# Attention load queues and tail order, and the order of the delta rows and gates

## The diff under test

The loads of the attention are split: five (two weight blocks, identity, query and key-value weights, a bias) go first on the SP queue, ahead of the first rows of x, and are counted by `loaded`; the nine others are issued by ScalarE's queue and counted by `rest_loaded`. In the tail (step 17, `TAIL`) VectorE places group 5 and chooses group 6 ahead of the result of the last pair, and places group 6 right behind the moments of group 7; TensorE's rank products and GpSimd's first half scatter of group 5 move to match. In the delta attention `state_rows` of group 0 is made at the end of the preceding period, behind `triangle_out` and ahead of the last state update; the gates are split in two, the first part ahead of `clipped`; two steps of the substitution come before `clipped` of group 2; GpSimd's residual add is moved behind `factors`; and TensorE makes gram 1 ahead of `state_predicted` of group 2.

```diff
@@ -188,7 +188,7 @@
         ps_up = [ps_qkv[0][:, 0:512], ps_qkv[0][:, 512:1024]]; ps_dn = [ps_oT[:], ps_o[:]]
 
         scattered = [m.sem(f"scattered{b}") for b in range(XB)]; padded = m.sem("padded"); added = [m.sem(f"added{b}") for b in range(2)]
-        loaded = m.sem("loaded"); x_loaded = [m.sem(f"x_loaded{i}") for i in range(4)]; edges = [m.sem(f"edges{i}") for i in range(B)]
+        loaded = m.sem("loaded"); rest_loaded = m.sem("rest_loaded"); x_loaded = [m.sem(f"x_loaded{i}") for i in range(4)]; edges = [m.sem(f"edges{i}") for i in range(B)]
         bias_made = m.sem("bias_made"); wpn_psum = m.sem("wpn_psum"); wpn_ready = m.sem("wpn_ready"); wc_psum = m.sem("wc_psum"); wc_ready = m.sem("wc_ready")
         var_ready = m.sem("var_ready"); rstd_ready = m.sem("rstd_ready"); z_ready = m.sem("z_ready"); zT_psum = m.sem("zT_psum"); zT_ready = m.sem("zT_ready")
         qkv_psum = m.sem("qkv_psum"); qkv_ready = m.sem("qkv_ready"); scored = m.sem("scored"); exp_ready = m.sem("exp_ready"); av_ready = m.sem("av_ready")
@@ -203,13 +203,14 @@
         down_psum = m.sem("down_psum"); ye_ready = m.sem("ye_ready")
         raw_loaded = [m.sem(f"raw_loaded{i}") for i in range(2)]; w_read = m.sem("w_read"); w_rounded = m.sem("w_rounded"); wT_psum = m.sem("wT_psum"); wT_ready = m.sem("wT_ready")
         consts["stale"] = m.sems[-32:]
-        LOADS = 14
+        LOADS, REST = 5, 9
         MADE = 7
         in_rows = x_in.rearrange("b (p j) d -> b p j d", j=TB)
         acc_rows = acc[0:T, :].rearrange("(b p j) d -> b p j d", p=P, j=TB)
         tiles_of = lambda n: [(2 * (n % NP2) + 1 + u) % TB for u in range(2)]
         x_of = lambda n, j: x[:, ((n // NP2) * TB + j) % XT, :]
         STEPS = range(-3, 2 * GROUPS + 7)
+        TAIL = 2 * GROUPS + 1
         here = lambda n: 0 <= n < NPAIR
         part_of = lambda s, lag: (s - lag) // 2 if (s - lag) % 2 == 0 and 0 <= (s - lag) // 2 < GROUPS else None
         block = stack.enter_context(nc.Block())
@@ -227,15 +228,12 @@
                 at = (2 * s) % XT
                 sp.dma_start(x[:, at:at + 2, :], in_rows[b, :, 2 * r:2 * r + 2, :]).then_inc(x_loaded[s % 4], 16)
 
+            for dst, src in ((wp, wa["WpT"].rearrange("(k p) n -> p k n", p=P)), (ident[:], consts["ident"]),
+                             (win[:, :, 0:D], wa["WqT"].rearrange("(k p) n -> p k n", p=P)), (win[:, :, D:C3], wa["WkvT"].rearrange("(k p) n -> p k n", p=P)),
+                             (bp[:], wa["bp"])):
+                sp.dma_start(dst, src).then_inc(loaded, 16)
             for s in range(4):
                 load_x(s)
-            for dst, src in ((ident[:], consts["ident"]), (mhalf[:], consts["mhalf"]), (wp, wa["WpT"].rearrange("(k p) n -> p k n", p=P)),
-                             (win[:, :, 0:D], wa["WqT"].rearrange("(k p) n -> p k n", p=P)), (win[:, :, D:C3], wa["WkvT"].rearrange("(k p) n -> p k n", p=P)),
-                             (bp[:], wa["bp"]), (braw[:, 0:D], wa["bq"].partition_broadcast(P)), (braw[:, D:2 * D], wa["bk"].partition_broadcast(P)),
-                             (braw[:, 2 * D:C3], wa["bv"].partition_broadcast(P)), (bo[:], wa["bo"].partition_broadcast(P)),
-                             (wo[:], wa["WoT"].rearrange("(k p) n -> p k n", p=P)), (iota[:], consts["iota8"].partition_broadcast(P)),
-                             (rw[:], w["router_w"].rearrange("(k p) n -> p k n", p=P)), (rb[:], w["router_b"].partition_broadcast(P))):
-                sp.dma_start(dst, src).then_inc(loaded, 16)
             sp.wait_ge(made, MADE)
             sp.wait_ge(made_dve, 2)
             sp.dma_start(slots[DUMP:DUMP + P, :], pad[:]).then_inc(cleared, 16)
@@ -320,7 +318,7 @@
             nc.gpsimd.iota(base[:], [[REGION, E]], base=0, channel_multiplier=0, allow_small_or_imprecise_dtypes=True).then_inc(made, 1)
             nc.gpsimd.iota(step[:], [[P, T // P]], base=0, channel_multiplier=0, allow_small_or_imprecise_dtypes=True).then_inc(made, 1)
             nc.gpsimd.iota(pad[:, D:D + 1].bitcast(U32), [[0, 1]], base=T, channel_multiplier=1).then_inc(made, 1)
-            pool.wait_ge(loaded, 16 * LOADS)
+            pool.wait_ge(rest_loaded, 16 * REST)
 
             def roots(s):
                 need(pool, var_ready, s + 1)
@@ -356,7 +354,9 @@
             for s in STEPS:
                 if here(s - 1):
                     residual(s - 1)
-                if part_of(s, 8) is not None:
+                if s == TAIL:
+                    scatter(GROUPS - 3, 0)
+                if part_of(s, 8) is not None and s != TAIL + 1:
                     scatter(part_of(s, 8), 0)
                 if here(s + 3):
                     roots(s + 3)
@@ -413,6 +413,7 @@
                     need(dve, wc_psum, k + 1)
                     nc.vector.tensor_copy(wc[:, k, :], ps_qkv[k][:, 0:C3]).then_inc(wc_ready, 1)
                 need(dve, wc_psum, KD + 1)
+                dve.wait_ge(rest_loaded, 16 * REST)
                 tt(bias[:], ps_qkv[0][:, 0:C3], braw, ALU.add).then_inc(wc_ready, 1)
                 need(dve, wc_ready, KD + 1)
 
@@ -528,16 +529,21 @@
                     scores(s - 1)
                 if s >= 0 and here(s + 3):
                     moments(s + 3)
-                if part_of(s, 6) is not None:
+                if part_of(s, 6) is not None and s != TAIL + 1:
                     choose(part_of(s, 6))
                 if here(s - 1):
                     weigh(s - 1)
+                if s == TAIL:
+                    place(GROUPS - 3)
+                    choose(GROUPS - 2)
                 if here(s - 2):
                     result(s - 2)
-                if part_of(s, 7) is not None:
+                if part_of(s, 7) is not None and s not in (TAIL, TAIL + 2):
                     place(part_of(s, 7))
                 if part_of(s, 3) is not None:
                     moments2(part_of(s, 3))
+                if s == TAIL:
+                    place(GROUPS - 2)
 
             dve.wait_ge(count_psum, 1)
             c.link(nc.vector.tensor_copy(cnt[:], ps_cnt))
@@ -608,6 +614,12 @@
 
         @block.scalar
         def _(act):
+            for dst, src in ((mhalf[:], consts["mhalf"]), (braw[:, 0:D], wa["bq"].partition_broadcast(P)), (braw[:, D:2 * D], wa["bk"].partition_broadcast(P)),
+                             (braw[:, 2 * D:C3], wa["bv"].partition_broadcast(P)), (bo[:], wa["bo"].partition_broadcast(P)),
+                             (wo[:], wa["WoT"].rearrange("(k p) n -> p k n", p=P)), (iota[:], consts["iota8"].partition_broadcast(P)),
+                             (rw[:], w["router_w"].rearrange("(k p) n -> p k n", p=P)), (rb[:], w["router_b"].partition_broadcast(P))):
+                act.dma_start(dst, src).then_inc(rest_loaded, 16)
+
             def normalised(s):
                 par = s % 2
                 need(act, rstd_ready, s + 1)
@@ -767,7 +779,7 @@
                 need(pe, z2_ready, 2 * ST * g + 2 * half + 2)
                 if half == 0:
                     need(pe, shifted, g)
-                    need(pe, idx_ready, g - 1)
+                    need(pe, idx_ready, g - 1 if g < GROUPS - 1 else g)
                 else:
                     need(pe, zT2_ready, 2 * g + 1)
                 for k in range(KD):
@@ -785,18 +797,21 @@
             def ranks(g):
                 b = g % 2
                 need(pe, hot_ready, g + 1)
-                need(pe, shifted, min(g + 2, GROUPS))
+                need(pe, shifted, g + 2 if g < GROUPS - 2 else g + 1)
                 mm(ps_k, tri[:], hsum[:, b].rearrange("p s e -> p (s e)"), start=True, stop=False)
                 mm(ps_k, ones[:], before[:, b, 0:ST, :].rearrange("p s e -> p (s e)"), start=False, stop=True).then_inc(rank_psum, 1)
 
             joined_weights()
+            pe.wait_ge(rest_loaded, 16 * REST)
             for s in STEPS:
                 if here(s + 1):
                     products(s + 1, 0)
-                if part_of(s, 7) is not None:
-                    ranks(part_of(s, 7))
+                    if part_of(s, 7) is not None:
+                        ranks(part_of(s, 7))
                 if here(s - 2):
                     turned_out(s - 2)
+                if not here(s + 1) and part_of(s, 7) is not None and s != TAIL + 2:
+                    ranks(part_of(s, 7))
                 if part_of(s, 4) is not None:
                     turned_rows(part_of(s, 4), 0)
                 if here(s + 1):
@@ -805,6 +820,8 @@
                     projected(s - 2)
                 if part_of(s, 4) is not None:
                     turned_rows(part_of(s, 4), 1)
+                if s == TAIL:
+                    ranks(GROUPS - 2)
                 if here(s + 2):
                     turned(s + 2)
                 if part_of(s, 4) is not None:
@@ -1114,11 +1131,13 @@
             def norms(n):
                 need(pool, var_ready, n * 2 + 1)
                 nc.gpsimd.tensor_tensor(rstd[:, 0:1], ve[:, 0:1], mhalf[:], ALU.pow).then_inc(rstd_ready, 1)
+                need(pool, var_ready, n * 2 + 2)
```

(26 more changed lines are left out.)

## What the kernel has to compute

```python
# layer 0: neighbours only
idx = jnp.stack([(i - 1) % s, i, (i + 1) % s], axis=1)
attn = jax.nn.softmax(jnp.einsum('bshd,bsnhd->bshn', q, k[:, idx]), axis=-1)
out = jnp.einsum('bshn,bsnhd->bshd', attn, v[:, idx]).reshape(b, s, d) @ Wo.T + bo
# layer 0, feed-forward: the two best of 8 experts
top_w, top_idx = jax.lax.top_k(softmax(x_flat @ router_w + router_b), 2)
output = output + comb[:, e:e + 1] * (gelu(x_flat @ expert_up[e].T) @ expert_down[e].T)
# layer 1: two coupled states, one step per row
r = clip(v_t - S^T kn, -1, 1)
S = a_t * S;  S = S + b_t * kn (v_t - kn S);   o = S^T q_t
R = aR_t * R; R = R + g_t * kn (r - kn R);     o = o + R^T q_t
```

## Where the time went without the edit

| | |
|---|---|
| time, median of 3 runs | 3460.13 us (3457.66 to 3465.66) |
| the profiled execution's own time | 3470.97 us |
| its span | 3469.2 us |
| TensorE busy (matmul) | 3172.4 us, 91% |
| VectorE busy | 2475.7 us, 71% |
| ScalarE busy | 1446.3 us, 42% |
| GpSimd busy | 898.0 us, 26% |
| chain that ended last, by engine | PE 36%, DVE 32%, issue 6% |
| DVE L1291 and L1290 in that chain (the substitution) | 8% and 8% |

### One profiled run, no edit

The page is one execution under the profiler, slowest core; times in us unless marked ns, Lnnn a source line. Parts: engine busy times, 40 slices in busy tenths (PEclk is TensorE's granted clock), DMA queues, the critical chain, the costliest instruction groups (busy, mean ns, idle before and its releaser), DMA issues.

```text
span 3469.2 us, 145126 instructions
## 1 busy us (share of the span) xinstructions
PE 3172.4 (91%) x64386; PEld 2372.4 (68%) x64386; DVE 2475.7 (71%) x5588; ACT 1446.3 (42%) x3274; POOL 898.0 (26%) x1045
## 2 busy tenths in 40 slices
PE   6885999998699999999999999999999999978999
PEld 4664999987466666666666766667666666656666
DVE  6983111120688888888888888888888888876997
ACT  1322222221354554455455544454445544533443
POOL 2444222212132223222322232322332233221000
PEclk9996999999899999999999999999999999999999
DMA  2217666666000000000000000000000000010100
GB/s 68 57 67 238 187 186 187 191 205 175 25 10 9 10 8 11 8 10 8 11 8 10 8 11 8 10 8 8 11 9 10 8 12 9 8 49 10 33 28 16
DMA packets 97900, 168.32 MB, mean 49 GB/s; under 512 B 15240, under 2 KB 71688, under 8 KB 97024
## 3 DMA queue, kind: packets, MB, share of 16 engines
q1 hardware_dynamic: 76688, 136.01, 12.0%
q0 software_dynamic: 19440, 21.97, 4.5%
q10 hardware_dynamic: 1152, 1.06, 0.1%
HBM read 118.80 MB, written 38.09 MB: 45 GB/s over the span
## 4 chain that ended last, share of the span: by engine, by line
PE 36%; DVE 32%; issue 6%; ACT 1%; POOL 0%; DVEq 0%; ACTq 0%; POOLq 0%
DVE da_eGn L1291 8%; DVE da_z L1290 8%; PE da_unit L1752 5%; PE da_C L1922 5%; PE da_unit L1952 4%; PE da_unit L1838 3%; PE da_A L1893 3%; PE da_B L1909 2%; PE da_A L1870 2%; PE da_B L1900 2%; DVE da_M L1314 2%; PE da_B L1882 2%; PE da_unit L1818 2%; PE da_B L1883 1%; DVE da_eGn L1294 1%
## 5 line engine op out<-in xcount | busy, mean ns | idle before, releaser
L1134 POOL TENSOR_TENSOR da_M<-da_M,da_decay 128x512 f32<-128x512 f32 x256 | 261.3, 1046 | 798.2 <-DVE da_TT L1296 439.8
L1548 ACT COPY da_Ub<-da_U 32x256 f32<-32x256 f32 x992 | 399.3, 403 | 16.6
L1291 DVE TENSOR_TENSOR da_eGn<-da_eGn,da_z 128x30 f32<-128x30 f32 (+14 forms) x960 | 328.4, 342 | 33.0
L1290 DVE TENSOR_TENSOR da_z<-da_eGn 128x30 f32<-128x30 f32 (+14 forms) x960 | 329.7, 343 | 27.6
L1752 PE MATMUL da_unit<-early_buffer,da_xnT 128*128 128x512 f32 x512 | 285.5, 644 | 10.4 <-DVE da_sp L1232 6.4
L1922 PE MATMUL da_C<-da_Ub,da_Km 128*64 128x256 f32 x1984 | 288.7, 410 | 0.8 <-issue 0.4
L1539 ACT COPY da_U<-da_A 128x256 f32<-128x256 f32 x256 | 95.3, 372 | 425.9 <-PE da_A L1893 425.8
L842 PEld LDWEIGHTS le_ps_qkv<-le_scr,le_up 128*128 128x128 f32 x2272 | 265.5, 193 | 4.8 <-ACT le_scr L672 1.8
L842 PE MATMUL le_ps_qkv<-le_scr,le_up 128*128 128x128 f32 x2272 | 267.5, 276 | 1.2 <-ACT le_scr L672 1.2
L1893 PEld LDWEIGHTS da_A<-da_W,da_TT 32*32 32x32 f32 x8192 | 127.9, 106 | 188.3 <-DVE da_W L1309 67.4
L1760 PE MATMUL da_unit<-da_xnT,early_buffer 128*128 128x128 f32 x2048 | 242.2, 277 | 9.9 <-ACT da_eGn L1531 9.9
(11 more groups left out here) (315 smaller groups left out, 6979.4 us busy)
## 6 DMA issues: line engine op xcount, KB each, us to landing
le_up<-in_upT SPq DMA_DIRECT2D x71, 1024.0 KB, 5.0
le_scr<-moe_slots SPq DMA_DIRECT2D x71, 129.0 KB, 4.2
le_down<-in_downT SPq DMA_DIRECT2D x8, 1024.0 KB, 12.7
early_buffer<-in_x SPq DMA_DIRECT2D x16, 256.0 KB, 4.0
moe_acc<-le_y SPq DMA_DIRECT2D x32, 128.0 KB, 2.5
da_x<-moe_acc SPq DMA_DIRECT2D x128, 32.0 KB, 1.8
stream<-da_xz SPq DMA_DIRECT2D x128, 32.0 KB, 1.6
stream<-da_y POOLq DMA_DIRECT2D x128, 32.0 KB, 2.9
```

What stands on the lines that cost most here:

```text
L1134: ins = nc.gpsimd.tensor_tensor(st_, st_, decay[:, par, rec, 2 * g:2 * g + 2].rearrange("p a b -> p (a b)").unsqueeze(2).to_broadcast([P, ...
L1290: c.link(tt(t, Xm[:, s + 1:C, s:s + 1].to_broadcast([P, below, s]), Xm[:, s:s + 1, 0:s].to_broadcast([P, below, s]), ALU.mult))
L1291: c.link(tt(Xm[:, s + 1:C, 0:s], Xm[:, s + 1:C, 0:s], t, ALU.add))
L1548: ins = nc.scalar.copy(Ub[rows_of(b), :, :, b, :], U[rows_of(b), rec])
```

## On the chip

Change in run time: -0.38%.

The changed kernel takes 3451.74 us (median of 20 runs, 3443.17 to 3459.19), the kernel before 3464.11 us (median of 20 runs, 3457.66 to 3471.14). The ratio is 0.9962, with a 95% interval of 0.9955 to 0.9969: about 13 us faster, where 44 us were forecast. The span of its profiled execution is 3452.5 us, against 3469.2 us.

The account below looks back on a forecast made before the run. Most gain was expected in the delta attention, whose period end hangs on VectorE's substitution and the hand-over to TensorE's solve. Savings of 34 + 6 + 4 = 44 us gave 3416 us, range 3398 to 3440 us.

Parts of the forecast that it names:

- the delta attention, with 34 us of the forecast: Delta attention: small savings recurring some 31 times, taken as 1.1 us a period, or 34 us.
- The W rows ahead of the last state update, 0.6 us a period: End of a delta period: W rows ahead of the state update let TensorE's solve start about 0.6 us sooner.
- VectorE is nearly full early in the period: Delta attention: the parts' savings do not all add because VectorE has little room early; 1.1 us a period taken.
- Gram 1 ahead and two early substitution steps, 0.6 us a period: Delta period: gram 1 starts the triangle about 0.4 us sooner; early substitution fills VectorE's gap, an estimated 0.2 us.
- The gates, nothing to 0.3 us a period: Delta period: gates ahead of the clipping release ScalarE sooner, given nothing to 0.3 us.
- Attention's start, 6 us: Attention's start: five weight loads first move TensorE's start from 15.45 us to an estimated 9 or 10 us: 6 us.
- Attention's tail, 4 us: Attention's tail: scatters save 5 us, but pads move only some 2.7 us earlier and become the last wait: 4 us.

## Review

### Why the prediction was right in direction and wrong in size

**The main cause.** The change is 13 us faster and not 44 us because the delta attention, with 34 us of the forecast, gave 11.7 us in the trace. Timed one by one against the kernel before, the W rows alone gave 9 us, the gates alone 12 us, gram and substitution alone cost 11 us, and the attention's part alone gave 2 us (up to 6 us by its interval). That adds up to 12 us; each part is uncertain by 3 to 5 us, and GpSimd's later residual add was in none of them. The forecast had read each part's saving, 0.2 to 0.6 us a period, at one hand-over between two engines and had carried it to the end of the period as if the next hand-over moved with it. In every trace the median period ends 22.1 us behind the start of TensorE's product for the clipping of group 3, so a saving counts only as far as it moves that product. In the median period at full clock this product starts 47.18 us behind the end of the triangle's transpose, in the changed kernel as in the kernel before (means 47.2 and 47.4 us).

**The W rows ahead of the last state update, 0.6 us a period: the step that failed first.** TensorE's first solve did start 0.59 us sooner. But VectorE does the same work up to the clipping of group 0, only in another order, so that clipping and TensorE's second solve came no sooner: 7.80 us behind the triangle with and without, in the kernel that moved the rows alone. In the waits of TensorE over all periods, the one for the W rows fell from 36.3 to 18.0 us in the whole change and the one for the clipping rose from 10.2 to 25.3 us. With the clipping moved ahead of a normalisation step, the changed kernel became 14 us faster still, and that wait fell to 13.9 us. The prediction had said in passing that VectorE is nearly full early in the period. That was the reason, but its sum took off no more than 0.1 to 0.4 us a period for it.

**TensorE's clock: a term that the prediction lacked.** The 9 us of the W rows alone did not come in the way forecast: periods that stayed at full clock were no shorter (69.45 against 69.54 us). The granted clock in the kernel before, in 2 us stretches behind a triangle that ended near 2139.6 us (stretch, its length, busy times of PE, PEld, DVE, ACT and POOL, PEclk, DMA):

```profile
2139.00:2141.00 2.00, 0.91 (x37) 0.72 (x35) 1.97 (x5) 0.59 (x1) 1.27 (x2) 1.00 0.00 0
...
2143.00:2145.00 2.00, 2.00 (x75) 1.59 (x66) 1.93 (x5) 0.32 (x1) 0.47 (x1) 0.50 0.00 0
2145.00:2147.00 2.00, 2.00 (x8) 0.78 (x7) 1.86 (x7) 0.00 (x0) 1.86 (x4) 0.50 0.17 40
```

TensorE stood for 1.09 us ahead of its first solve, and the clock went from 2.4 to 1.2 GHz shortly behind it. Such falls began within 7 us of a triangle 18, 12, 13 and 15 times in the four traces with the rows in their old place, and 11, 8 and 10 times in three with the rows first; a fourth, with half the instructions in the state outputs, has 5, and 6 more within 9 us. Over the timed runs the mean clock was 0.960 to 0.964 in the former and 0.969 to 0.971 in the latter (0.962 before, 0.969 in the changed kernel and with the rows alone). An estimate of what that is worth: among 28 timed runs of the kernel before, a run with 0.001 more of the clock was 1.0 us shorter (correlation -0.6). The 0.007 that the rows gave are then 7 us, most of the 9 us of the rows alone and about half of the 13 us of the whole change. That the change came out faster by as much as it did is to that extent luck. The Trainium skill tells in "TensorE: Matmul & The Clock Gate", section "HAM oscillation — how this bites in real kernels", of a kernel in which waits of about 3 to 5 us between groups of matmuls send the array back to its slow clock again and again. The trace agrees that such falls recur at one place, but here the wait ahead of the fall was 1.09 us.

**Gram 1 ahead and two early substitution steps, 0.6 us a period: wrong in sign.** Alone they made the kernel 0.3% slower (ratio 1.0031, 1.0017 to 1.0045). The prediction took VectorE's chain from the grams to the triangle as the only one. The period's other side is TensorE's product for the clipping of group 3. In the kernel before that product ended 47.83 us behind the triangle and the clipping began at 48.02 us, with VectorE idle for 0.04 us: the two were tied. Room on VectorE alone could save about 0.1 us, and it came back as waiting: VectorE's wait for the products ahead of the clippings rose from 26.5 to 43.3 us in total, and its idle time ahead of the clipping of group 3 from 0.04 to 0.70 us in the median period. That is why the 0.6 us did not come. Why 11 us were lost instead stays open: periods at full clock were as long as before (69.6 against 69.5 us), and the slightly lower clock of these runs (0.960 against 0.962) makes only some 2 us by the estimate above.

**The gates, nothing to 0.3 us a period: under-sized.** Alone they gave 0.4 us, the largest single gain; the clock of these runs (0.964 against 0.962) makes some 2 of its 12 us by the estimate above. ScalarE had stood in order behind the gates' exponential for its input; with that input sooner, TensorE's inner outputs came 0.9 us sooner, and its product for the clipping of group 3 some 0.5 us sooner in the mean period at full clock (46.8 against 47.4 us, each uncertain by 0.2 us).

**Attention's start, 6 us: over-sized.** Behind the five loads that go first, TensorE began at 12.59 us instead of 15.45 us, where 9 or 10 us had been forecast. Its next products gained only 0.4 us, as VectorE now got its first rows of x at 13.69 us instead of 4.63 us and the copy that TensorE needs comes behind those moments. **Attention's tail, 4 us: right in size and reason.** The scatters ended 6.8 us sooner and the pads moved 2.35 us. The first load of the experts' stage waited for the last scatter before (landed at 318.12 us) and waits for the last pad now (314.27 us), so it goes out 3.9 us sooner. In the measured time of the attention's part alone only 2 us of the stages' gain show, within an interval of -1 to 6 us.

### What to carry to other kernels

When two operations on a full engine only change places, list every later hand-over of that engine in the period and ask which one the other engine meets next: the first of them moves, the others don't. Before an engine in the chain is relieved, look up by how much the *other* engine is behind at the hand-over where the chain enters it; a tie within 0.2 us means that both sides have to be shortened. Where a small part repeats, time the parts singly: here a part that cost 11 us was hidden under two that gave 21 us. And before a difference between two traces is called an effect, look at a second trace of the unchanged code: here the same delta attention put one solve at 32.20 and at 32.75 us.

### What the runs showed of the hardware

Instructions came by DMA in packets during the run (513 on the queue that goes with TensorE, one for about 256 of its instructions), and in blocks of 32 to 64 small matmuls TensorE seems to run dry: of the holes over 0.2 us inside such blocks in the full-clock periods, every one ended 1.1 to 1.6 us behind the landing of an instruction packet, 38 in the kernel before and 69 in the changed one. Holes over 0.15 us between two starts of one line, in matmuls of 32 columns and up to 48 us behind the triangle, add up to 2.0 us a period in the kernel before, 2.3 us with the same delta attention behind the changed attention, and 2.5 us in the changed kernel. Since the same code shows 2.0 and 2.3 us, the size depends on more than the order. With half the instructions in the state outputs 32 packets fewer came, for 8192 TensorE instructions fewer, and the holes fell to 1.3 us. That late instructions used up the lead of TensorE is neither shown nor ruled out, as that kernel's blocks of matmuls also took less time.

VectorE's products of decay and key (128x512, two inputs from SBUF) took 0.68 us by themselves. Of the 64 of one kind (L1281) in the changed kernel, 48 ran while GpSimd ran an elementwise operation: 31 met little of it and took 0.73 us, as in the kernel before, and 17 took 1.48 us in the mean, up to 1.53 us. Before, there was one met in the same place, and it took 0.71 us; with the gates alone moved there were 8, at 1.42 us. In all VectorE was busy for 14.6 us more than before (2490.3 against 2475.7 us). What that cost the kernel was not measured. The chain of the changed kernel shows two in a row:

```profile
1169.43 1.45 DVE da_FSl L1281
1170.88 1.45 DVE da_FSl L1282
```

The Trainium skill states in the "GPSIMD Engine Reference", section "8. Key points", that GpSimd shares its SBUF interfaces with VectorE and contends with VectorE instructions of two SBUF inputs; the trace agrees, 1.45 us against 0.68 us.
